# Group statistics of the first image spread by TensorE products instead of memory round trips, with the q and k weights prepared first

## What was changed

For image 0, VectorE aggregates each channel, TensorE multiplies the channel means, and then the channel second moments about the group's mean, by a matrix that holds 1/6 within a group (a new input, loaded ahead of the weights); VectorE and GpSimd make factor and offset on the channels themselves. Image 0's four legs of transfers of statistics go. The magnitudes are added up over the channel halves on VectorE, and two products of 384 columns replace eight of 192. VectorE scales and splits the weights of q and k first; those of v and of the output projection, and the statistics of image 1, follow. In SyncE's order the q parts of pair 0 are stacked two slots before its k parts; image 1's statistics are read behind these, and its factors are written and read behind the stacks of pairs 1 and 2.

```diff
-RSTD_SECOND_SLOT = 11
-STACK_FIRST_SLOTS = {16: 0, 18: 1, 20: 2}
-NORM_SECOND_SLOTS = (17, 19)
+RSTD_SECOND_SLOT = 2
+STACK_FIRST_SLOTS = {14: (0, (0,)), 16: (0, (1,)), 18: (1,), 20: (2,)}
+STATS_SECOND_SLOT = 17
+AGGREGATE_SECOND_SLOT = 1
+NORM_SECOND_SLOTS = (2, 4)
...
-        w_f32 = prob_pairs[:, 0, 0:2, 0:3 * C]
-        wp_f32 = prob_pairs[:, 0, 2:4, 0:C]
-        w_abs = prob_pairs[:, 1, 0:2, 0:3 * C]
-        wp_abs = prob_pairs[:, 1, 2:4, 0:C]
+        w_f32 = prob_pairs[:, 0, 0:2, 0:4 * C]
+        w_abs = prob_pairs[:, 1, 0, 0:4 * C]
+        w_sum = prob_pairs[:, 1, 1, 0:4 * C]
+        means = probs[:, 0, 0:2, 0:2 * P]
...
-            sp.dma_start(w_f32[:, 0, :], qkv_wT[0:P, :]).then_inc(const_loaded, MOVE)
-            for r in range(2):
-                sp.dma_start(w_f32[CB * r:CB * (r + 1), 1, :], qkv_wT[P:C, :]).then_inc(const_loaded, MOVE)
-            sp.dma_start(wp_f32[:, 0, :], proj_wT[0:P, :]).then_inc(const_loaded, MOVE)
-            for r in range(2):
-                sp.dma_start(wp_f32[CB * r:CB * (r + 1), 1, :], proj_wT[P:C, :]).then_inc(const_loaded, MOVE)
+            sp.dma_start(means, group_mean).then_inc(means_loaded, MOVE)
+            for w, cols in ((qkv_wT, slice(0, 3 * C)), (proj_wT, slice(3 * C, 4 * C))):
+                sp.dma_start(w_f32[:, 0, cols], w[0:P, :]).then_inc(weights_loaded, MOVE)
+                for r in range(2):
+                    sp.dma_start(w_f32[CB * r:CB * (r + 1), 1, cols], w[P:C, :]).then_inc(weights_loaded, MOVE)
...
-            write_stats(0)
-            read_stats(0)
-            write_norm(0)
             write_stats(1)
-            read_norm(0)
-            read_stats(1)
-
-            def stack_pair(par, p):
-
-
-                for stack, row, parts in ((q_stack, 2 * D * p, (qk_hi, qk_lo, qk_hi)),
-                                          (k_stack, C + 2 * D * p, (qk_hi, qk_hi, qk_lo))):
+
+            def stack_pair(par, p, of=(0, 1)):
+
+
+                both = ((q_stack, 2 * D * p, (qk_hi, qk_lo, qk_hi)), (k_stack, C + 2 * D * p, (qk_hi, qk_hi, qk_lo)))
+                for stack, row, parts in (both[i] for i in of):
...
+                        stack_pair(st.parity, *STACK_FIRST_SLOTS[s])
+                    if st.first and s == STATS_SECOND_SLOT:
+                        read_stats(1)
+                    if st.second and s == NORM_SECOND_SLOTS[0]:
                         write_norm(1)
-                    if st.first and s == NORM_SECOND_SLOTS[1]:
+                    if st.second and s == NORM_SECOND_SLOTS[1]:
                         read_norm(1)
...
-            pe.wait_ge(setup, 5)
-            for i in range(4):
-                ps = extra_ps[:, 0:C] if i == 3 else (scores_ps[:, i, 0:C] if i < 2 else max_ps[:, 0, 0:C])
-                w = (wp_abs[:, :, :] if i == 3 else w_abs[:, :, C * i:C * (i + 1)])
-                pe.matmul(ps, ones[:, :], w[:, 0, :], start=True, stop=False)
-                last = pe.matmul(ps, ones[0:CB, :], w[0:CB, 1, :], start=False, stop=True)
+            pe.wait_ge(means_loaded, MOVE)
+            for step_done, column in ((FIRST_AGGREGATED, 0), (FIRST_SPREAD, 1)):
+                pe.wait_ge(first_step, step_done)
+                for t in range(2):
+                    to, o = heads_ps[:, 2 * column + t:2 * column + t + 1], slice(P * t, P * (t + 1))
+                    pe.matmul(to, means[:, 0, o], first_stats[:, 0, column:column + 1], start=True, stop=False)
+                    last = pe.matmul(to, means[0:CB, 1, o], first_stats[0:CB, 1, column:column + 1],
+                                     start=False, stop=True)
+                last.then_inc(first_mean, 1)
+
+            pe.wait_ge(setup, 4)
+            for i in range(2):
+                last = pe.matmul(scores_ps[:, i, 0:2 * C], ones[:, :], w_sum[:, 2 * C * i:2 * C * (i + 1)],
+                                 start=True, stop=True)
             last.then_inc(l1_ready, 1)
...
+            pool.wait_ge(shift_set, 1)
+            pool.wait_ge(first_step, FIRST_SPREAD + 2)
+            nc.gpsimd.tensor_tensor(chan_norm[:, 0, :, 0], first_var[:, :], minus_half[:, :],
+                                    ALU.pow).then_inc(first_norm, 1)
+            pool.wait_ge(first_norm, 1)
+            nc.gpsimd.tensor_tensor(chan_norm[:, 0, :, 1], first_offset[:, :], chan_norm[:, 0, :, 0],
+                                    ALU.mult).then_inc(first_norm, 1)
...
-            dve.wait_ge(const_loaded, MOVE * 8)
             for t in range(2):
-                for w, absolute in ((w_f32, w_abs), (wp_f32, wp_abs)):
-                    nc.vector.scalar_tensor_tensor(out=absolute[:, t, :], in0=w[:, t, :], scalar=-1.0,
-                                                   in1=w[:, t, :], op0=ALU.mult,
-                                                   op1=ALU.max).then_inc(setup, 1)
-            statistics(0)
-            for n in range(2 * HALVES):
-                half_statistics(1, n)
+                dve.wait_ge(stats_step, HALVES * (t + 1))
+                nc.vector.bn_aggr(first_stats[:, t, :],
+                                  half_stats[:, t, :, :].rearrange("p a b -> p (a b)")).then_inc(first_step, 1)
+
+            dve.wait_ge(weights_loaded, 6 * MOVE)
+            nc.vector.scalar_tensor_tensor(out=w_abs, in0=w_f32[:, 1, :], scalar=-1.0, in1=w_f32[:, 1, :],
+                                           op0=ALU.mult, op1=ALU.max).then_inc(setup, 1)
+
+            dve.wait_ge(first_mean, 1)
+            nc.vector.tensor_tensor(first_offset[:, :], first_stats[:, :, 0], heads_ps[:, 0:2],
+                                    ALU.subtract).then_inc(first_step, 1)
+            dve.wait_ge(first_step, FIRST_AGGREGATED + 1)
+            nc.vector.tensor_tensor(first_square[:, :], first_offset[:, :], first_offset[:, :],
+                                    ALU.mult).then_inc(first_step, 1)
+            dve.wait_ge(first_step, FIRST_AGGREGATED + 2)
+            nc.vector.tensor_tensor(first_stats[:, :, 1], first_stats[:, :, 1], first_square[:, :],
+                                    ALU.add).then_inc(first_step, 1)
+
+            nc.vector.scalar_tensor_tensor(out=w_sum, in0=w_f32[:, 0, :], scalar=-1.0, in1=w_f32[:, 0, :],
+                                           op0=ALU.mult, op1=ALU.max).then_inc(setup, 1)
+            dve.wait_ge(setup, 3)
+            nc.vector.scalar_tensor_tensor(out=w_sum, in0=w_abs, scalar=0.5, in1=w_sum,
+                                           op0=ALU.mult, op1=ALU.add).then_inc(setup, 1)
+
+            dve.wait_ge(first_mean, 2)
+            nc.vector.tensor_scalar(first_offset[:, :], heads_ps[:, 0:2], -1.0, None, ALU.mult).then_inc(first_step, 1)
+            nc.vector.tensor_scalar(first_var[:, :], heads_ps[:, 2:4], EPS, None, ALU.add).then_inc(first_step, 1)
+
             dve.wait_ge(l1_ready, 1)
-            nc.vector.tensor_reduce(l1_max[:, 0:2], scores_ps[:, 0:2, 0:C], AX_X, ALU.max).then_inc(setup, 1)
-            nc.vector.tensor_reduce(l1_max[:, 2:3], max_ps[:, 0, 0:C], AX_X, ALU.max).then_inc(setup, 1)
-            nc.vector.tensor_reduce(l1_max[:, 3:4], extra_ps[:, 0:C], AX_X, ALU.max).then_inc(setup, 1)
-            dve.wait_ge(setup, 8)
+            for i in range(2):
+                nc.vector.tensor_reduce(l1_max[:, 2 * i:2 * i + 2],
+                                        scores_ps[:, i, 0:2 * C].rearrange("p (s c) -> p s c", s=2), AX_X,
+                                        ALU.max).then_inc(setup, 1)
+            dve.wait_ge(setup, 6)
...
+            dve.wait_ge(setup, 9)
+            for i in range(4):
+                sec = slice(C * i, C * (i + 1))
+                nc.vector.tensor_scalar(w_f32[:, :, sec], w_f32[:, :, sec], rescale[:, i:i + 1], None,
+                                        ALU.mult).then_inc(setup, 1)
+                if i == 1:
+                    dve.wait_ge(setup, 11)
+                    nc.vector.tensor_copy(w_hi[:, :, 0:2 * C], w_f32[:, :, 0:2 * C]).then_inc(setup, 1)
+                    dve.wait_ge(setup, 12)
+                    nc.vector.tensor_tensor(w_lo[:, :, 0:2 * C], w_f32[:, :, 0:2 * C], w_hi[:, :, 0:2 * C],
+                                            ALU.subtract).then_inc(qk_weights, 1)
             nc.vector.tensor_scalar(exp_scale[:, :], unscale[:, 0:1], unscale[:, 1:2], SCALE,
                                     ALU.mult, ALU.mult)
             nc.vector.tensor_scalar(proj_unscale[:, :], unscale[:, 2:3], unscale[:, 3:4], None, ALU.mult)
-            dve.wait_ge(setup, 11)
-            for i in range(3):
-                sec = slice(C * i, C * (i + 1))
-                nc.vector.tensor_scalar(w_f32[:, :, sec], w_f32[:, :, sec], rescale[:, i:i + 1], None,
-                                        ALU.mult).then_inc(setup, 1)
-            nc.vector.tensor_scalar(wp_f32[:, :, :], wp_f32[:, :, :], rescale[:, 3:4], None,
-                                    ALU.mult).then_inc(setup, 1)
-            dve.wait_ge(setup, 15)
```

(120 more changed lines are left out.)

2 lines of the change are left out of this document (1 added, 1 removed).

## What the kernel has to compute

```python
def _gn(v, G=32, eps=1e-05):
    g = v.reshape(B_, G, C_ // G, H_, W_)
    m = jnp.mean(g, axis=(2, 3, 4), keepdims=True)
    s = jnp.var(g, axis=(2, 3, 4), keepdims=True)
    return ((g - m) / jnp.sqrt(s + eps)).reshape(v.shape)
...
    xt = x.reshape(B, C, N).transpose(0, 2, 1)
    qkv = jnp.einsum('bnc,oc->bno', xt, qkv_w)
    qkv = qkv.reshape(B, N, 3, NUM_HEAD, DIM_HEAD).transpose(2, 0, 3, 1, 4)
    q, k, v = (qkv[0], qkv[1], qkv[2])
    attn = jnp.einsum('bhnd,bhmd->bhnm', q, k) * SCALE
    attn = jax.nn.softmax(attn, axis=-1)
    out = jnp.einsum('bhnm,bhmd->bhnd', attn, v)
    out = out.transpose(0, 2, 1, 3).reshape(B, N, C)
    out = jnp.einsum('bnc,oc->bno', out, proj_w) + proj_b
    return out.transpose(0, 2, 1).reshape(B, C, H, W)
...
x = x + _L0_conv_ref(_gn(x), qkv_w, proj_w, proj_b)
```

## Where the time went without the edit

| what | value |
|---|---|
| median of 3 runs (lowest, highest) | 1489.29 us (1485.42, 1489.77) |
| profiled execution: time, span | 1487.5 us, 1485.7 us |
| busy over the span: PE, DVE, ACT, POOL | 95%, 78%, 80%, 88% |
| first product of q and k of image 0 starts (after POOL xhat_b, 29.88 to 32.00) | 32.14 us |
| six issues of q and k of pair 0, then landed | 39.53 to 43.39, 47.3 us |
| first product of the row maxima starts | 47.34 us |
| first attention exponential starts | 83.34 us |
| eight parts of the magnitude products, 192 columns, PE | 12.03 to 19.60 us |
| PE busy in 0 to 10, 10 to 24, 24 to 32, 32 to 47 us | 0.00, 7.56, 0.00, 9.17 us |

### Its profile

How to read it: one execution, slowest core, us unless ns; L and a number is a source line. 1 busy time by engine, 2 the same in 40 slices (tenths; PEclk the granted TensorE clock), 3 DMA queues, 4 the chain that set the end, 5 groups by cost and what they waited for, 6 DMA issues and landing times.

```text
span 1485.7 us, 51069 instructions
## 1 busy us (share of the span) xinstructions
PE 1417.9 (95%) x22044; PEld 634.1 (43%) x22044; DVE 1160.2 (78%) x2008; ACT 1194.7 (80%) x1999; POOL 1313.9 (88%) x639
## 2 busy tenths in 40 slices
PE   3799999999999999999999999999999999999986
PEld 1234444444444444444444444444444444453332
DVE  4788788788888878887887788778878887877822
ACT  2278897988889797888979788797988979787774
POOL 4169998999989999998999899898999989989993
PEclk9799999999999999999999999999999999999999
DMA  4313151423526152251514226261332414131202
GB/s 109 65 45 89 38 117 46 104 44 84 100 59 113 49 98 50 78 105 59 113 49 96 52 73 111 59 110 29 99 72 65 91 48 92 38 95 39 73 17 86
DMA packets 88729, 110.02 MB, mean 74 GB/s; under 512 B 38968, under 2 KB 51384, under 8 KB 88504
## 3 DMA queue, kind: packets, MB, share of 16 engines
q1 hardware_dynamic: 88504, 106.76, 31.6%
HBM read 42.71 MB, written 13.14 MB: 38 GB/s over the span
## 4 chain that ended last, share of the span: by engine, by line
PE 60%; ACT 12%; DMA 8%; SPq 7%; POOL 7%; DVE 3%; issue 3%; DVEq 0%; POOLq 0%; ACTq 0%
PE max_ps L537 16%; PE scores_ps L537 15%; PE heads_ps L657 14%; PE extra_ps L537 9%; ACT probs L802 7%; PE extra_ps L615 6%; DMA sums_spread<-sums_sb 6%; SPq L429 5%; POOL prob_pairs L869 4%; POOL prob_pairs L875 2%; ACT qk_hi L727 2%; DVE half_max L968 1%; ACT xhat_a_hi L765 1%; SPq L365 1%; DVE qk_lo L1002 1%
## 5 line engine op out<-in xcount | busy, mean ns | idle before, releaser
L968 DVE TENSOR_REDUCE half_max<-max_ps 128x1 f32<-128x512 f32 x1536 | 981.7, 682 | 193.2 <-PE max_ps L537 174.5
L802 ACT ACTIVATE probs<-scores_ps,exp_scale 128x512 f32<-128x512 f32 x1536 | 967.1, 696 | 158.9 <-PE scores_ps L537 147.8
L869 POOL TENSOR_TENSOR prob_pairs<-probs 128x1024 f32<-128x1024 f32 x380 | 892.9, 2378 | 83.4 <-ACT probs L802 83.1
L537 PE MATMUL max_ps<-k_stack,q_stack 96*32 96x512 f16 x6144 | 624.3, 385 | 16.9 <-DVE half_max L968 12.1
L537 PE MATMUL scores_ps<-q_stack,k_stack 98*32 98x512 f16 x6144 | 617.9, 381 | 8.4 <-ACT probs L802 8.0
L657 PE MATMUL heads_ps<-probs,v_sb 128*32 128x512 f32 x3072 | 404.1, 595 | 2.3 <-ACT probs L802 1.0
L537 PEld LDWEIGHTS max_ps<-k_stack,q_stack 96*32 96x32 f16 x6144 | 181.2, 96 | 327.2 <-DVE half_max L968 156.4
L537 PEld LDWEIGHTS scores_ps<-q_stack,k_stack 98*32 98x32 f16 x6144 | 181.3, 96 | 177.7 <-ACT probs L802 59.6
L875 POOL TENSOR_TENSOR prob_pairs<-prob_pairs 128x1024 f32<-128x1024 f32 x96 | 226.1, 2379 | 0.0
L615 PE MATMUL extra_ps<-prob_pairs,ones 128*32 128x512 f32 x1128 | 140.0, 592 | 0.0
L657 PEld LDWEIGHTS heads_ps<-probs,v_sb 128*32 128x32 f32 x3072 | 100.8, 110 | 69.4 <-issue 13.6
(11 more groups left out here) (139 smaller groups left out, 936.6 us busy)
## 6 DMA issues: line engine op xcount, KB each, us to landing
q_stack<-qk_hi SPq DMA_DIRECT2D x96, 128.0 KB, 3.9
k_stack<-qk_hi SPq DMA_DIRECT2D x96, 128.0 KB, 5.0
inv_sb<-inv_rows SPq DMA_DIRECT2D x47, 256.0 KB
x_sb<-x SPq DMA_DIRECT2D x16, 512.0 KB, 6.6
x_sb<-x SPq DMA_DIRECT2D x32, 256.0 KB, 7.7
x_res<-x SPq DMA_DIRECT2D x16, 512.0 KB, 3.8
out<-x_res SPq DMA_DIRECT2D x15, 512.0 KB, 3.2
q_stack<-qk_lo SPq DMA_DIRECT2D x48, 128.0 KB, 3.9
```

The lines of the kernel that those rows point to most:

```text
L537: last = pe.matmul(to[at:at + D, :], weights[:, at:at + D], moving, start=start, stop=stop)
L802: nc.scalar.activation(probs[:, a, s % RING, HALF * half:HALF * (half + 1)], scores_ps[:, u_bank(s, u), :], ACT.Exp, scale=exp_scale[:, 0: ...
L869: nc.gpsimd.tensor_tensor(prob_pairs[:, a, q, :], probs[:, a, (s - 1) % RING, :], probs[:, a, s % RING, :], ALU.add).then_inc(pairs_added, 1)
L968: nc.vector.tensor_reduce(half_max[:, a, tile, half:half + 1], max_ps[:, bank, :], AX_X, ALU.max).then_inc(max_read[bank], 1)
```

## Expected

The attention loop sets the pace from about 90 us, unchanged, so its earlier start counts: 8.2 + 1.9 - 2.5 = 7.6 us off 1489.3 us, predicting 1481.7 us, range 1477.5 to 1486.5 us.

## Timing with the edit

New time over old: 0.9972, so close to no change.

The changed kernel takes 1484.66 us (median of 22 runs, 1478.77 to 1491.13) against 1489.13 us for the kernel before (22 runs, 1485.19 to 1496.63): a ratio of 0.9972 with a 95% interval from 0.996 to 0.9984, which is 2.4 to 6.0 us off 1489.13 us. The profiled execution has a span of 1481.4 us, 4.3 us less than before.

What follows compares the result with a forecast made beforehand.

Steps and rivals of the forecast that it cites:

- Four legs through memory replaced: Before image 0's normalisation: replacing four small transfers, together 11.7 us, lets normalisation start near 15.8 us, 8.2 us earlier.
- The q and k weights hold up nothing: Before the first q and k product: weights ready near 22 us, before the low parts end near 23.9 us.
- Stacking q first: Before the first row maximum: three of six issues leave the way, another 1.9 us; start near 37.3 us.
- Image 1's factors are late: Image 1's normalisation: factors queue behind three stacks, land near 51 us, wanted at 48.3 us; about 2.5 us lost.
- Strongest way to the other side: Lead-in: factors some 10 us later, TensorE stands at lower clock, VectorE blocked; 1491 us; chance of slower 0.04.

## Review

### Why the prediction had the direction and mis-sized the gain

The main cause of the measured outcome: image 0 is normalised 8.02 us earlier, but only 3.20 us of that reach the first attention exponential, because the change put the transfers of image 1's statistics and factors behind the stacks of q and k and left the load of image 2 directly in front of these stacks. With the statistics and factors alone moved back ahead of and between the stacks, image 1 was normalised at 53.21 us instead of 55.34, the first exponential came at 76.21 us instead of 80.14 (83.34 before; about 1.8 of these 3.9 us go with a higher clock of TensorE in that one trace), and the kernel took 1480.12 us, a ratio of 0.992 (0.9893 to 0.9946) to the kernel before where the changed kernel has 0.9972 (0.996 to 0.9984). With the load moved too, and the clock about as in the changed kernel, the first exponential came at 76.46 us: 6.88 us of the 8.02 had arrived. The rest, some 1.2 us, was lost ahead of all this, where VectorE and GpSimd delay each other before the first product of q and k.

The forecast was 7.6 us off, 1481.7 us, within 1477.5 to 1486.5 us, and more than 0.3% faster with a chance of 0.78. Measured were 1484.66 us and a ratio of 0.9972, 4.2 us (2.4 to 6.0) off 1489.13 us: inside the range, the sum too large by a factor of 1.8, and with 0.28% just on the other side of the bound to which 0.78 had been given. That the time fell inside the range owes more to the width of the range than to the steps, two of which were wrong and a third mis-sized. Point by point:

- **Four legs through memory replaced, 8.2 us.** Held. 8.02 us measured. The four one-column products of each round took 2.1 us together (9.75 to 11.84 us), estimated at 2; the factor and offset were done at 15.99 us. From the end of the statistics at 9.3 us the terms that the forecast names lead to 15.3 us, not to the 15.8 it gives, so the agreement is closer than its terms.
- **The q and k weights hold up nothing, ready near 22 us.** Wrong. They were ready at 25.09 us and the first product started 6.79 us ahead instead of 8.2. VectorE's scaling and subtraction ran under GpSimd's two subtractions and took 2.35 and 2.76 us. With GpSimd made to wait, the subtraction took 0.96 us. A scaling took 0.42 us in the kernel before, where GpSimd was idle; 22 us holds only with such durations, and GpSimd was busy here. GpSimd's second subtraction was held up as well (2.42 us instead of 2.12), so that the low parts were ready at 24.28 us. Together that took 1.2 us of the 8.02.
- **Stacking q first, 1.9 us; the first row-maximum product near 37.3 us.** Wrong: 41.83 us, 5.51 us ahead instead of 10.1. SyncE issues in program order. The write of image 1's statistics waited until 28.94 us for VectorE, and held the load of image 2, which then lay directly in front of the stacks: the first stack went out at 31.94 us, and TensorE could start 6.5 us after the last k part was issued instead of 4.6 before. With the load ahead of that write, it was 3.4 us, and what stacking q first was to give was there: the first row-maximum product was 8.4 us ahead of the kernel before (38.97 us) where the first product of q and k was 6.2 us ahead. So the step that failed is the transfers that stand in front of the stacks, which the sum put at nothing.
- **Image 1's factors are late and cost 2.5 us.** The mechanism was right and its size wrong: the term that was mis-sized is their landing, near 51 us in the forecast. (51 against the 48.3 us at which they were wanted is 2.7 us, not 2.5, and sixteen issues of 0.65 us from 31.5 us on end at 41.9 and not near 43; both slips are small.) With the aggregation of image 1 behind image 2's statistics and the load in front, the row maxima were free to start at 39.21 us, and ScalarE waited 5.12 us for the factors and began at 54.63 us; with only the one or only the other edit it began at 54.72 and 55.09 us. The stacks' issues ended at 44.2 us in the changed kernel, and the write of the factors, 1.5 KB, took 6.9 us to land there and 4.4 to 5.8 us in the four other kernels with that order (4.4 before), against 3.5 in the estimate. By itself this kept the first exponential at 79.47 us, 3.87 us ahead of the kernel before, whatever came earlier.
- **What the sum left out** (the forecast had it only in its way to the other side): the same queue delays the statistics too. Their read took 6.2 us behind the first stack and the load, where image 0's took 1.54 us on idle queues. VectorE stood until 42.28 us, then had image 2's statistics to make (2.45 us) before the first row maximum, work that had been hidden. That put the row maxima at 45.30 us, and made VectorE, not the factors, the wall in front. With the aggregation moved behind image 2's statistics the row maxima came at 42.14 us, and the exponential stopped 0.67 us further on, at the factors.
- **Strongest way to the other side** (factors some 10 us later, TensorE standing still, VectorE blocked on late statistics, 1491 us): half of it came about. VectorE was blocked, for 7.46 us; but the factors were 3.6 us later than forecast and not 10, and the kernel did not become slower.

What of the times stays open: the medians gain more than the lead-in in the five timed experiments. With the transfers moved, the lead-in is 7.1 us shorter, and the interval of the ratio says 8.1 to 16.0 us (of 1491.63 us, the time of the kernel before in that series). For the changed kernel, 3.2 us lie inside 2.4 to 6.0 us. The kernel before moved from 1489.13 to 1491.63 us between the series, and the changed kernel was not timed again beside the experiments, so the surplus of a few microseconds is not explained.

### What to carry to other kernels

When a stage moves earlier, follow every in-order queue that it shares with the next piece of work, here the one that issues all transfers: small transfers on which an engine waits belong in front of bulk ones that nobody needs yet. Count what this costs where the small one must itself be waited for: moved in front, the read of the statistics held the first stack until 33.34 us (31.94 in the changed kernel). Work that used to hide in an engine's idle time becomes visible when a wait is put in front of it in program order. And take the duration of a VectorE operation from a row in which GpSimd was doing what it will be doing then.

### What the runs showed of the hardware that was not expected

**VectorE stands still under GpSimd.** The changed kernel's four equal scalings, in the view of that line, 9 to 27 us (min, median, max ns):

```profile
L994 DVE TENSOR_SCALAR prob_pairs<-prob_pairs,rescale x4: 407/408/2347, 19.0 to 25.3; 128x384 f32<-128x384 f32 x4
```

One of four, the first, took 2347 ns instead of 407: it ran from 19.03 us on, GpSimd's subtraction from 19.04 to 21.16 us, and it ended at 21.37 us, 0.2 us after that. The Trainium skill, "SBUF — State Buffer", section "Who interferes with whom", says that VectorE shares a pair of memory ports with GpSimd, that casts and scalings in a two-port mode need it, and a subtraction of two operands from that memory needs its read side, and that whoever comes second waits for the whole instruction. By that rule the traces agree, in both directions, where the order of the two is clear: 0.96 us alone against 2.76 us for the subtraction, which began 0.47 us behind GpSimd's (21.86 and 22.33 us), and GpSimd's own second operation 2.42 us instead of 2.12 when VectorE's cast (21.74 to 22.30 us) was first. For the first scaling it is not clear: VectorE's start is 0.01 to 0.02 us ahead of GpSimd's in all six traces with that order, and it was VectorE that waited.

**A small transfer costs what is queued in front.** Nine KB of statistics took 1.54 us to read with idle queues. Image 1's, in the same size, took 6.2 us behind the first stack and the load (4.9 and 7.0 us in two other kernels with that order), 4.9 us behind the load alone, 3.1 and 3.5 us behind the first stack alone, and 1.7 us with neither in front; the DMA share was 1.09 in the stretch from 36 to 42 us of the changed kernel. The Trainium skill, "DMA: Bandwidth & Descriptors", section "Queues, rings and completion order", states that each transfer engine takes the descriptors of a queue in the order in which they were put there; the traces agree with it as far as these five cases go, but don't tell waiting in that order from sharing the bandwidth.

**TensorE's clock gave 2 us in one trace.** In the second lead-in step TensorE works through the row maxima and image 1's first projection without a gap, and in that stretch the granted clock was 0.51 to 0.54, close to 1.2 GHz of its two levels, with and without the moved load. With only image 1's transfers moved, it had risen to 2.4 GHz before that projection was over, ahead of 0.99 us of idle time, and was 1.00 in the two stretches that follow (63.70 to 76.20 us). With the load moved as well, it had risen too before the like idle time of 0.95 us (1.00 from 62.5 to 62.9 us) and stayed up through it, but was back at 0.50 from 66 to 68 us, and the two stretches have 0.72 and 0.80. The changed kernel did the same (1.00 from 66.0 to 68.6 us, 0.50 from 69.4 to 72 us). So that the clock rises ahead of this idle time does not settle whether it stays up. From the first row maximum to the first exponential that made 33.1 us in the one and 35.3 us in the other, as in the kernel before. There is one trace of each, so whether the order of the work or the single execution decides it is open; either way, a shift in the lead-in isn't carried through one for one.
